# Cross-attention and experts: a small copy moved within ScalarE's order, and two bias products made one

## The diff under test

In ScalarE's order, in the first slot of batches 2 to 7, the copy `agT` moves from behind the fourth exponential to behind the third, ahead of the high half of attention. For every slot, VectorE makes all four biases with one product after both maxima, and signals them with one semaphore; before, it made one product for each pair of heads, each signalled by itself and each behind the maxima of its own pair.

```diff
-        s_bias = [sem("score_bias0"), sem("score_bias1")]
+        s_bias = sem("score_bias")
...
                 for h in range(REP):
                     if n < GROUPS:
-                        if h % 2 == 0:
-                            act.wait_ge(s_bias[h // 2], g + 1)
+                        if h == 0:
+                            act.wait_ge(s_bias, g + 1)
                         ins = a_.activation(probs[:, h, :], ps_s[h // 2][:, (h % 2) * KEYS:(h % 2 + 1) * KEYS],
...
+                    if h == 2 and s == 0 and 2 <= b < B:
+                        gated(g)
                     if h == 2 and early_att(n):
                         att_high(g, n)
...
-                if s == 0 and 2 <= b <= B + 1:
+                if s == 0 and b == B + 1:
                     gated(g)
...
                     for t in range(2):
                         dve.wait_ge(s_max[t], g + 1)
-                        pair = slice(2 * t, 2 * t + 2)
-                        v_.tensor_tensor(sbias[:, pair], smax[:, pair], qscale[:, pair],
-                                         ALU.mult).then_inc(s_bias[t], 1)
+                    v_.tensor_tensor(sbias[:, :], smax[:, :], qscale[:, :], ALU.mult).then_inc(s_bias, 1)
...
                 for t in range(2):
                     dve.wait_ge(s_max[t], g + 1)
-                    v_.tensor_tensor(sbias[:, head_pair(t)], top[:, head_pair(t)], qscale[:, head_pair(t)],
-                                     ALU.mult).then_inc(s_bias[t], 1)
+                v_.tensor_tensor(sbias[:, :], top[:, :], qscale[:, :], ALU.mult).then_inc(s_bias, 1)
```

## The computation

```python
q = _rope(_rms_norm(q, q_norm_w), draft_position_ids)
k = _rope(_rms_norm(k, k_norm_w), full_position_ids)
scores = jnp.einsum('bhqd,bhkd->bhqk', q, k) * SCALE
probs = jax.nn.softmax(scores, axis=-1)
attn = jnp.einsum('bhqk,bhkd->bhqd', probs, v)
x = x + attn @ Wo.T
...
h = jnp.einsum('bth,eih->beti', _layernorm(x), down_w)
a = jax.nn.silu(h)
out = jnp.einsum('beth,bte->bth', jnp.einsum('beti,ehi->beth', a, up_w), gate)
x = x + out
```

## The kernel as it stood

| what | value |
|---|---|
| time, median of 3 runs | 321.97 us (321.22 to 322.07) |
| the profiled execution's own time | 321.68 us |
| its span | 319.9 us |
| TensorE (PE) busy | 308.4 us, 96% |
| VectorE (DVE) busy | 282.8 us, 88% |
| ScalarE (ACT) busy | 242.2 us, 76% |
| GpSimd (POOL) busy | 226.3 us, 71% |
| share of TensorE matmuls in the chain that ended last | 78% |
| granted TensorE clock | full in all 40 slices |

### One profiled run, no edit

How to read it: one execution, slowest core, us unless ns; L and a number is a source line. 1 busy time by engine, 2 the same in 40 slices (tenths; PEclk the granted TensorE clock), 3 DMA queues, 4 the chain that set the end, 5 groups by cost and what they waited for, 6 DMA issues and landing times.

```text
span 319.9 us, 6652 instructions
## 1 busy us (share of the span) xinstructions
PE 308.4 (96%) x1918; PEld 262.9 (82%) x1918; DVE 282.8 (88%) x622; ACT 242.2 (76%) x877; POOL 226.3 (71%) x351
## 2 busy tenths in 40 slices
PE   7997999999999999999999999999999999999984
PEld 7474868888888889889888888889888898887873
DVE  4889998999989998999889998899889988889874
ACT  2898998768787777678887777688876777687841
POOL 5899968888878788397784788477794885465300
PEclk9999999999999999999999999999999999999999
DMA  7902221201000100001000100001000000001000
GB/s 236 344 2 71 96 86 64 67 16 35 1 2 17 50 2 1 2 17 51 0 1 9 38 22 0 0 16 49 0 0 0 6 30 0 0 3 34 2 0 33
DMA packets 7081, 11.23 MB, mean 35 GB/s; under 512 B 912, under 2 KB 5392, under 8 KB 7056
## 3 DMA queue, kind: packets, MB, share of 16 engines
q1 hardware_dynamic: 6480, 9.62, 9.3%
q0 software_dynamic: 288, 1.05, 0.9%
q10 hardware_dynamic: 288, 0.26, 0.2%
HBM read 9.88 MB, written 1.05 MB: 34 GB/s over the span
## 4 chain that ended last, share of the span: by engine, by line
PE 78%; DVE 10%; issue 4%; ACT 3%; POOL 3%; DMA 1%; DVEq 0%; SPq 0%; POOLq 0%; ACTq 0%
PE ps_tr L1241 9%; PE ps_pT L1241 7%; PE ps_o L1236 5%; PE ps_s L1236 4%; PE ps_s L1238 4%; PE ps_o L1237 4%; PE ps_o L1238 4%; PE ps_s L1237 4%; PE ps_q L1236 4%; PE ps_kv L1236 4%; PE ps_kv L1238 4%; PE ps_q L1238 4%; PE ps_kv L1237 4%; PE ps_q L1237 4%; PE ps_pT L1238 3%
## 5 line engine op out<-in xcount | busy, mean ns | idle before, releaser
L697 ACT ACTIVATE probs<-ps_s,sbias,qscale 128x256 f32<-128x256 f32 x116 | 64.3, 562 | 35.1 <-DVE sbias L963 35.0
L823 DVE TENSOR_TENSOR pT_lo<-ps_pT,pT_hi 128x512 fp32r<-128x512 f32 x64 | 43.5, 683 | 6.1 <-ACT pT_hi L565 6.1
L565 ACT ACTIVATE pT_hi<-ps_pT 128x512 fp32r<-128x512 f32 x64 | 38.1, 598 | 8.1 <-PE ps_pT L1241 7.9
L263 POOL TENSOR_TENSOR qrot<-qprod 128x256 f32<-128x256 f32 x31 | 22.9, 738 | 29.6 <-DVE qprod L857 29.3
L1241 PE MATMUL ps_pT<-ident,probs 128*128 128x128 f32 x256 | 38.3, 273 | 1.2 <-DVE probs L992 0.5
L1236 PE MATMUL ps_s<-kT_lo,qT_hi 128*128 128x256 f32 x128 | 38.7, 303 | 0.1
L857 DVE TENSOR_TENSOR qprod<-ps_q,q_tab 128x1024 f32<-128x1024 f32 x31 | 37.8, 1221 | 1.0 <-PE ps_q L1261 0.2
L470 POOL TENSOR_TENSOR probs<-probs,rsums_pool 128x512 f32<-128x512 f32 x31 | 32.9, 1062 | 8.1 <-DVE rsums_pool L1193 8.1
L956 DVE TENSOR_REDUCE ps_o<-ps_s 128x2 f32<-128x512 f32 x58 | 37.4, 688 | 0.5 <-PE ps_s L1238 0.5
L1241 PEld LDWEIGHTS ps_pT<-ident,probs 128*128 128x128 f32 x256 | 30.6, 140 | 8.1 <-issue 1.3
L1238 PE MATMUL ps_s<-kT_hi,qT_hi 128*128 128x256 f32 x128 | 36.0, 281 | 0.0
(11 more groups left out here) (240 smaller groups left out, 991.7 us busy)
## 6 DMA issues: line engine op xcount, KB each, us to landing
w_raw<-in_weights SPq DMA_DIRECT2D x9, 512.0 KB, 3.7
x_ln<-in_x SPq DMA_DIRECT2D x8, 128.0 KB, 2.1
w_hi<-in_weights POOLq DMA_DIRECT2D x2, 512.0 KB, 5.5
x_res<-in_x SPq DMA_DIRECT2D x8, 128.0 KB, 2.1
out<-later_tokens SPq DMA_DIRECT2D x8, 128.0 KB, 1.9
ctx_raw<-in_ctxT SPq DMA_DIRECT2D x6, 128.0 KB, 2.0
w_raw<-in_weights SPq DMA_DIRECT2D x2, 256.0 KB, 4.2
ffn_in_w<-in_experts_in SPq DMA_DIRECT2D x1, 136.0 KB, 5.6
```

The lines of the kernel that those rows point to most:

```text
L565: return a_.activation(dst, src, ACT.Copy)
L697: ins = a_.activation(probs[:, h, :], ps_s[h // 2][:, (h % 2) * KEYS:(h % 2 + 1) * KEYS], ACT.Exp, bias=sbias[:, h:h + 1], scale=qscale[:, ...
L823: return v_.tensor_tensor(dst, src, hi.bitcast(F32), ALU.subtract)
```

## Timing with the edit

Change in run time: +2.1%.

The changed kernel takes 328.48 us (median of 4 runs, 328.05 to 329.98) against 321.6 us: 1.0214 times the time before, 95% interval 1.0186 to 1.0242. It is 6.9 us slower, where no more than a change within 0.3% was forecast (321.6 us).

The account below looks back on a forecast made before the run. The prediction took TensorE to bound the middle of the kernel, so only its waits mattered. Sum: 321.97 - 1.2 (copy's wait removed) + 0.8 (later bias) = 321.6 us, range 320.7 to 322.6.

Parts of the forecast that it names:

- In other slots the later exponentials have slack: Outside the third slots, exponentials after the bias were claimed to absorb the 0.13 us delay, so no cost was counted there.
- a wait of TensorE already stood in the list: Third slot: output's weights wait 0.18 us for attention's low half, 1.7 us over 6; each grows 0.13 us, 0.8 us back.
- Its own way to the other side: Output waits for attention's low half in first slots too; 0.13 us shows in third and fourth: 323.8 us; slower 0.11.
- only TensorE's present waits count: Mid-kernel, TensorE runs almost without gaps, so only a stretch in which it waits is worth anything; two waits touch the change.
- The size of the delay: At a slot's first exponential: one bias product behind both maxima starts it near 188.67 instead of 188.54, 0.13 us later.
- the product end at the same place as the pair: On VectorE, the single bias product was claimed to end at 188.64, as the pair did, its next instruction no sooner.
- The copy's gain: First slots of batches 2 to 7: earlier copy removes the query transposes' wait, six times 0.2 us, 1.2 us off.

## Looking back

### Why the prediction was wrong

The forecast was 321.6 us, within 0.3% of before; the kernel took 328.48 us, 1.0214 times the time before (1.0186 to 1.0242).

**The main cause** is the bias product behind both maxima. The work runs in 32 slots, one for each batch and key group, and every slot's first exponential on ScalarE waits for its bias. It now starts 0.23 us later, it stood at the head of chains without slack, and so three of the four slots of a batch became 0.22 us longer. With the single bias product alone, the copy left in its old place, the kernel took 329.38 us against 321.5 (1.0232, 1.0197 to 1.0266). It is the waiting that costs and not the merging: with one collision (below) taken out, the whole change took 326.7 us with the merged product and 325.9 us with two separate products that both stood behind both maxima.

**The step that failed** is "In other slots the later exponentials have slack". The prediction looked for slack only at the low half of attention, where a wait of TensorE already stood in the list. It gave 0.8 us to that wait, which went from 1.7 us to no more than 1.9. Its own way to the other side, 323.8 us, went by the same wait. The delay took other ways, which no list of waits shows, as nobody waited there yet:

- In the first slot of a batch ScalarE was busy for 6.88 of the 6.90 us from its first exponential on, up to a copy that VectorE already waited 0.41 us for and needs before its next maxima. The delay of the exponential went through this chain undiminished: 8.67 us from one slot's maxima to the next's became 8.90.
- TensorE's transposes of the first pair's probabilities began 0.06 us after VectorE had scaled them. They now wait for it, 4.5 us in all, from 0.4.
- In the third slot TensorE's query transposes began 0.06 us after the low half of the keys was ready. They now wait for it, 2.7 us in all, from 0.2.

The conclusion drawn from a TensorE that is 96% busy, that only TensorE's present waits count, was too narrow: ScalarE and VectorE together formed chains that were as long as TensorE's.

**The size of the delay** was forecast as 0.13 us and was 0.23 (first exponential 1.38 us after the start of the maxima, then 1.61). 0.13 us of it is the wait for the second maximum, as forecast: with the two products of before and only the first exponential waiting for both, it came at 1.51 us, and that kernel took 323.38 us against 321.88 (1.0052, 1.0032 to 1.0071). The other 0.10 us is VectorE's own: before, the second product started 0.04 us after the maxima ended, with the first product running in between; the single one, with nothing in between, started 0.13 us after. The prediction had the product end at the same place as the pair. With a spare product, read by nobody, put in between, the single one started 0.04 us after the maxima again, and the kernel went from 326.7 to 324.19 us.

**What no term foresaw** is a collision worth 2 us. In slot 3 VectorE and GpSimd each split a weight. Before, both started at 57.92 us, and VectorE took 0.68 us. After, VectorE's chain was a little later and GpSimd a little earlier, so that GpSimd began 0.19 us ahead; VectorE's instruction then took 2.78 us. With GpSimd's split made to wait for VectorE's, VectorE's took 0.68 us again and the kernel 326.7 us instead of 328.48.

The Trainium skill, "SBUF — State Buffer", section "Who interferes with whom", says that a VectorE instruction with two inputs in SBUF contends with a GpSimd instruction that reads SBUF, and that "Issue order, not op shape, decides who blocks." By that rule, the trace agrees: the same two instructions cost VectorE 0.68 us with its own first and 2.78 us with GpSimd's 0.19 us ahead.

**The copy's gain** of 1.2 us was forecast from a wait that the move did take away. With the move alone the ratio was 0.9985 (0.9967 to 1.0003), about 0.5 us and not clear of nothing; the trace between the first and the last maxima was 0.9 us shorter. The mechanism was right, the size too large: the wait was 0.23 us in a slot, and TensorE's order became 0.14 us shorter (9.34 to 9.20 us from the first to the second slot of one batch). VectorE's interval there didn't move (8.67 us), as it hangs on ScalarE, whose work was only put in another order. With the later bias, TensorE lost in the second slot what the move had given it in the first. The kernel took 328.48 us with the move and 329.38 without, ratios 1.0214 and 1.0232 with overlapping intervals.

**The sum**, by the starts of the maxima from first to last: 278.24 us before, 284.68 after, 6.4 us more. Taking the collision out gives 1.9 back (282.73), filling VectorE's standstill another 2.0 (280.69). What is left, 2.4 us, is the wait for the second maximum, less the copy's gain. The kernel that differs from the moved copy by this wait and the order of the two splits had 280.24 us, against 277.36: 2.9 us for the wait.

### What to carry to other kernels

A list of waits shows where an engine stands still now, not where it soon would: before delaying an instruction, follow what hangs on it and compare the end of each operand with the start of its reader, for a reader that starts within 0.1 us of its operand will wait for nearly all of a new delay. Look also for an engine off the list that works without a gap from the delayed instruction to the one that lets the next round begin: that chain passes the delay on whole. Don't make the first of two uses wait for what only the second needs, even to save an instruction. Where two engines split work with all operands in SBUF and start within a few tenths of a microsecond of each other, fix their order by a semaphore, or a shift of 0.2 us elsewhere may cost what it cost here, 2.1 us on VectorE beside a GpSimd instruction of 2.42 us.

### What the runs showed of the hardware

- VectorE started a small product 0.13 us after the end of the maximum that it depends on when it had nothing to do in between, and 0.04 us after it when another small instruction ran in the meantime (0.10 us with two products that both waited). In the kernel with the single product, an added instruction of 0.14 us thus gave 2.5 us back (326.7 to 324.19 us). What in the engine makes the difference was not tried.
- VectorE's subtraction of 128x512 with two SBUF operands took 0.68 us when it started together with GpSimd's of 128x1024 or when GpSimd's waited for its end, and 2.78 us when it started 0.19 us behind, in both kernels in which it did; GpSimd's took 2.95 us when they started together and 2.42 us otherwise.
